# Moving the next chunk's layer norm and its transposes into the middle of the current chunk, with other PSUM banks for the small tiles

**Profile.** How to read it: one execution, slowest core, us unless ns; L and a number is a source line. 1 busy time by engine, 2 the same in 40 slices (tenths; PEclk the granted TensorE clock), 3 DMA queues, 4 the chain that set the end, 5 groups by cost and what they waited for, 6 DMA issues and landing times.

```text
span 1459.8 us, 15703 instructions; the slowest of 8 cores (1441.9 to 1459.8 us)
## 1 busy us (share of the span) xinstructions
PE 1021.4 (70%) x4896; PEld 500.1 (34%) x4896; DVE 486.6 (33%) x1095; ACT 528.5 (36%) x1062; POOL 107.2 (7%) x121
## 2 busy tenths in 40 slices
PE   1000287777787778877777877788777787778875
PEld 0000043433343333433334433334333443333432
DVE  0000233334333443333343334333334333443332
ACT  2222133343334433433333434333433334434332
POOL 2000000000000000000000000000000000000000
PEclk9555587788877887887777877877877787788787
DMA  4454100000000000000000000000000000000000
GB/s 115 136 140 140 38 11 19 29 30 29 29 30 29 29 29 26 18 20 25 29 29 29 29 30 29 30 16 14 30 29 30 29 29 29 29 30 29 15 1 29
DMA packets 17238, 53.76 MB, mean 37 GB/s; under 512 B 2756, under 2 KB 2756, under 8 KB 17158
## 3 DMA queue, kind: packets, MB, share of 16 engines
q1 hardware_dynamic: 9216, 33.56, 6.7%
q10 hardware_dynamic: 7942, 19.21, 4.7%
HBM read 35.99 MB, written 16.78 MB: 36 GB/s over the span
## 4 chain that ended last, share of the span: by engine, by line
PE 51%; ACT 15%; DVE 12%; DMA 11%; issue 9%; DVEq 1%; ACTq 1%; POOLq 0%
PE pv L607 12%; PE pal L729 8%; PE pw L729 5%; PE pq L492 4%; PE pk L407 4%; ACT L524 3%; PE pk L658 2%; PE pk L655 2%; ACT bsc L669 2%; DVE wstf L674 2%; PE pq L655 2%; PE pq L658 2%; DVE bsc L671 2%; DVE bsc L666 2%; DVE xnf L555 1%
## 5 line engine op out<-in xcount | busy, mean ns | idle before, releaser
L607 PE MATMUL pv<-wb_h,xnt_h 128*128 128x512 bf16 x512 | 188.6, 534 | 31.3 <-DVE g_h L599 31.3
L758 POOL TENSOR_TENSOR xb<-bsc,xb 128x1024 f32<-128x1024 f32 x32 | 76.7, 2398 | 839.9 <-DVE bsc L755 839.9
L729 PE MATMUL pal<-wo_h,yt_h 128*128 128x512 bf16 x256 | 114.3, 597 | 17.9 <-ACT yt_h L718 13.2
L407 PE MATMUL pv<-wv_h,xnt_h 128*128 128x512 bf16 x512 | 116.6, 381 | 0.0
L607 PEld LDWEIGHTS pv<-wb_h,xnt_h 128*128 128x128 bf16 x512 | 63.6, 129 | 143.0 <-issue 127.4
L666 DVE TENSOR_TENSOR bsc<-pq,m0r 128x512 f32<-128x512 f32 x32 | 22.1, 691 | 259.6 <-PE pq L658 259.6
L407 PE MATMUL t<-rm_h,xnt_h 128*128 128x16 bf16 x256 | 11.2, 170 | 125.7 <-DMA rb<-yt_h 125.7
L492 PE MATMUL pq<-wq_h,xnt_h 128*128 128x512 bf16 x256 | 67.1, 385 | 34.7 <-ACT wq_h L323 17.2
L711 PE MATMUL pal<-wst_h,vh_h 128*128 128x128 bf16 x128 | 18.7, 301 | 100.6 <-ACT wst_h L679 100.6
L669 ACT ACTIVATE bsc<-bsc 128x1024 f32<-128x1024 f32 x32 | 33.8, 1056 | 148.6 <-DVE bsc L666 148.6
L729 PE MATMUL pw<-wo_h,yt_h 128*128 128x512 bf16 x256 | 80.6, 445 | 4.8
(11 more groups left out here) (147 smaller groups left out, 1702.0 us busy)
## 6 DMA issues: line engine op xcount, KB each, us to landing
xb<-x SPq DMA_DIRECT2D x32, 512.0 KB, 3.6
out<-xb SPq DMA_DIRECT2D x32, 512.0 KB, 2.6
bsc<-wv ACTq DMA_DIRECT2D x4, 512.0 KB, 3.6
xb<-wv ACTq DMA_DIRECT2D x4, 512.0 KB
bsc<-wb ACTq DMA_DIRECT2D x4, 512.0 KB, 3.6
xb<-wb ACTq DMA_DIRECT2D x4, 512.0 KB
bsc<-wo ACTq DMA_DIRECT2D x4, 512.0 KB, 3.5
xb<-wo ACTq DMA_DIRECT2D x4, 512.0 KB
```

The source lines that it names most:

```text
L407: last = e.matmul(dest_ap, xnth(k), wh[:, co:co + nblk], start=(k == 0), stop=(k == KCH - 1 and extra is None))
L607: e.matmul(dst, xnth(k), T["wb_h"][:, co:co + 512], start=(k == 0), stop=False)
L729: last = e.matmul(dst, T["yt_h"][:, k * 128:(k + 1) * 128], T["wo_h"][:, co:co + 512], start=(k == 0), stop=(k == KCH - 1))
L758: E("pool", lambda e, xt=xt: e.tensor_tensor(xt[:], T["bsc"][:], xt[:], op=ALU.add), reads=[T["bsc"], xt], writes=[xt])
```

**Timings so far.**

| | before |
|---|---|
| time, median of 2 runs | 1467.36 us (1461.15 to 1473.56) |
| profiled execution: time, and span of its slowest core | 1461.58 us, 1459.8 us |
| all cores of it | 1441.9 to 1459.8 us |
| PE busy | 1021.4 us (70%) |
| ScalarE, VectorE, GpSimd busy | 528.5, 486.6, 107.2 us |
| PE's share of the chain that ended last | 51% |
| mean granted TensorE clock, that core | 0.765 |
| granted clock at 804 to 806 us, and at 812 to 814 us | 0.50, 1.00 |
| granted clock at 822 to 824, 826 to 828 and 832 to 834 us | 1.00, 0.50, 1.00 |
| PE waits at L711, L569, L607, in 10 slots | 31.5, 19.6, 9.6 us |

**Computes.**

```python
xn = layernorm(x)                                  # x: 16 x 2048 x 1024
q, k, v = xn @ Wq.T, xn @ Wk.T, xn @ Wv.T          # 8 heads of 64; v is 1024 wide
b = (q * k).sum(-1) / 8                            # one number per token and head
a = -softplus(xn @ Walpha.T + bias).sum(-1)
# log-space recurrence over time, per head:
#   ln = logaddexp(a + ln, b);  state = exp(a) * state + exp(b) * v
#   y = sum over heads of state * exp(-ln)
s = y @ Wo.T
g = silu(xn @ base_w.T + 2 * lora(xn, softmax(router(xn)).astype(bfloat16)))
out = x + s * g
```

**Modification.**

`front` is split in three. `front_ln(si+1)`, which loads the chunk after the next one and normalizes the next one, is emitted in `mid(si)` after the copies of v and before the small transposes. The eight transposes, `front_tr_mm(si+1)`, come after the carry matmuls (L699), before L711. ScalarE's two copies into `xnt_h` come after `mid(si)`, ahead of `back(si)`. Since t0 and t1 now hold the transposed chunk at that time, the transposes of `bq` and `eet` and the state update move to t1, `pq` and `pk`. The router and LoRA projection moves to the head of the slot. Unused branches are deleted.

```diff
-        def front(si):
+        def front_ln(si):
...
-            tr_batch(T["xnf"], T["xnf"], T["xnt_h"], T["xnt_h"], 0)
+        def front_tr_mm(si):
+            if si >= NS:
+                return
+            for half in range(2):
+                tp = T[tps[half]]
+                def tr4(e, half=half, tp=tp):
...
+                E("pe", tr4, reads=[T["xnf"], T["idf"]], writes=[tp])
+        def front_tr_evac(si):
+            if si >= NS:
+                return
+            for half in range(2):
+                tp = T[tps[half]]
+                co = half * 512
+                E("act", lambda e, tp=tp, co=co: e.activation(
+                    out=T["xnt_h"][:, co:co + 512], in_=tp[:], func=AF.Copy),
+                  reads=[tp], writes=[(T["xnt_h"], f"h{half}")])
 
         def mid(si):
...
+            proj_group(T["t0"][:, 0:16], T["t0"], "rm", ...)
             for part in range(2):
                 def qmm(e, part=part):
...
             proj_group(T["pk"][:], T["pk"], "wk", lambda k: k * 512, 512)
-            proj_group(T["t0"][:, 0:16], T["t0"], "rm", ...)
...
             E("dve", lambda e: e.tensor_copy(T["vh_h"][:, 512:1024], T["pv"][:, 512:1024]),
               reads=[(T["pv"], "h1")], writes=[(T["vh_h"], "h1")])
+            front_ln(si + 1)
             E("pe", lambda e: e.transpose(T["t1"][0:8, 0:128], T["av"][:], T["idf"][:]),
...
-            E("pe", lambda e: e.transpose(T["t0"][0:8, 0:128], T["bq"][:], T["idf"][:]),
-              reads=[T["bq"], T["idf"]], writes=[T["t0"]])
-            E("act", lambda e: e.activation(out=T["ebt"][:], in_=T["t0"][0:8, 0:128], func=AF.Exp),
-              reads=[T["t0"]], writes=[T["ebt"]])
+            E("pe", lambda e: e.transpose(T["t1"][0:8, 384:512], T["bq"][:], T["idf"][:]),
+              reads=[T["bq"], T["idf"]], writes=[T["t1"]])
+            E("act", lambda e: e.activation(out=T["ebt"][:], in_=T["t1"][0:8, 384:512], func=AF.Exp),
+              reads=[T["t1"]], writes=[T["ebt"]])
...
-            E("pe", lambda e: e.transpose(T["t0"][0:128, 0:8], T["eet"][:], T["id8"][:]),
-              reads=[T["eet"], T["id8"]], writes=[T["t0"]])
+            E("pe", lambda e: e.transpose(T["pq"][0:128, 0:8], T["eet"][:], T["id8"][:]),
+              reads=[T["eet"], T["id8"]], writes=[T["pq"]])
...
-            for hf, bank in [(0, "t0"), (1, "t1")]:
+            for hf, bank in [(0, "pq"), (1, "pk")]:
                 def nemm(e, hf=hf, bank=bank):
...
                 E("pe", ycar,
                   reads=[T["cwh"], nch_], writes=[T[bank]])
+            front_tr_mm(si + 1)
...
         for si in range(NS):
             mid(si)
-            front(si + 1)
+            front_tr_evac(si + 1)
             back(si)
```

More of the change, by code:

```diff
@@ L414, in proj_group @@
             E("pe", g, reads=reads, writes=[dest_res])
-        import os as _os
-        TRB = _os.environ.get("KERN_TRBATCH", "1") == "1"
-        PIPE = _os.environ.get("KERN_PIPE", "1") == "1"
         SBANKS = ("pal", "pw")
[L420 to L448, removed]
-        def front(si):
+        def front_ln(si):
             if si >= NS:
@@ L478, in front @@
               reads=[xt, T["rstd"], T["mrstd"]], writes=[T["xnf"]])
-            tr_batch(T["xnf"], T["xnf"], T["xnt_h"], T["xnt_h"], 0)
+        def front_tr_mm(si):
[4 more added lines that the diff above has]
+                def tr4(e, half=half, tp=tp):
+                    last = None
+                    for j in range(4):
+                        k = half * 4 + j
+                        last = e.transpose(tp[:, j * 128:(j + 1) * 128],
+                                           T["xnf"][:, k * 128:(k + 1) * 128], T["idf"][:])
+                    return last
+                E("pe", tr4, reads=[T["xnf"], T["idf"]], writes=[tp])
[8 more added lines that the diff above has]
+                  reads=[tp], writes=[(T["xnt_h"], f"h{half}")])
         def mid(si):
@@ L485, in mid @@
             zlast = T[f"zlast{s}"]
+            proj_group(T["t0"][:, 0:16], T["t0"], "rm", lambda k: k * 16, 16,
+                       extra=lambda e: e.matmul(T["t0"][:, 0:16], T["ones2"][:], T["rb2"][:],
+                                                start=False, stop=True),
+                       extra_reads=[T["ones2"], T["rb2"]])
             for part in range(2):
@@ L498, in mid @@
             proj_group(T["pk"][:], T["pk"], "wk", lambda k: k * 512, 512)
[L499 to L502, removed]
             proj_group(T["pal"][:], T["pal"], "wal", lambda k: k * 512, 512,
@@ L633, in mid @@
               reads=[T["cwt"]], writes=[T["cwh"]])
-            E("dve", lambda e: e.tensor_tensor(T["bmpt"][:], T["t0"][0:8, 0:128], T["ptt"][:],
+            E("dve", lambda e: e.tensor_tensor(T["bmpt"][:], T["t1"][0:8, 384:512], T["ptt"][:],
                                                op=ALU.subtract),
-              reads=[T["t0"], T["ptt"]], writes=[T["bmpt"]])
+              reads=[T["t1"], T["ptt"]], writes=[T["bmpt"]])
             E("act", lambda e: e.activation(out=T["eet"][:], in_=T["bmpt"][:], func=AF.Exp,
@@ L642, in mid @@
               reads=[T["ptt"]], writes=[T["epend"]])
-            E("pe", lambda e: e.transpose(T["t0"][0:128, 0:8], T["eet"][:], T["id8"][:]),
-              reads=[T["eet"], T["id8"]], writes=[T["t0"]])
-            E("act", lambda e: e.activation(out=T["eecol_h"][:], in_=T["t0"][:, 0:8], func=AF.Copy),
-              reads=[T["t0"]], writes=[T["eecol_h"]])
+            E("pe", lambda e: e.transpose(T["pq"][0:128, 0:8], T["eet"][:], T["id8"][:]),
+              reads=[T["eet"], T["id8"]], writes=[T["pq"]])
+            E("act", lambda e: e.activation(out=T["eecol_h"][:], in_=T["pq"][:, 0:8], func=AF.Copy),
+              reads=[T["pq"]], writes=[T["eecol_h"]])
             for hb in range(2):
@@ L764, in build_nc @@
         load_slot(0)
-        front(0)
+        front_ln(0)
+        front_tr_mm(0)
+        front_tr_evac(0)
         emit_prep()
```

**Estimate beforehand.** Small-operation chains that idle PE, and the half clock after them, were taken as the bound; +3.85 and -0.6 made about +3.2 us a slot, less 0.4 for the clock about +2.8, +88 us in all: 1555 us, range 1500 to 1590.

**Effect.** Slower: a run takes 6.7% more time than it did.

| | before | after |
|---|---|---|
| time, median | 1466.93 us | 1563.79 us |
| ratio after to before | | 1.0666, 95% interval 1.0623 to 1.0708 |
| span of the slowest core, profiled | 1459.8 us | 1561.1 us |
| PE busy | 1021.4 us | 1079.9 us |
| mean granted clock, core 3 | 0.765 | 0.779 |

The change made the kernel 97 us slower. In the profiled executions, both on core 3, 31 slots take (1546.0 - 209.9) - (1446.6 - 201.1) = 90.6 us more, 2.9 us each; the last of them has no next layer norm, and the others take more. Another 8.8 us lie ahead of the first slot's L705. Of these 3.7 us come before its transpose of av (182.87 us before, 186.55 after): the router's weights arrive last, at about 174.5 us in both kernels, and with its projection in front, q and k of slot 0 can't be made while the other weights load, as they were before (at 29.66 and 45.12 us).

The account below looks back on a forecast made before the run.

Parts of the forecast that it names:

- The delay of the copy: Ahead of the FFN product: ScalarE's copy of the transposed decay starts 3.1 us later, behind the layer norm.
- `bq` in t1: Ahead of the FFN product: the transpose of `bq` and its Exp queue between the others, about 0.75 us more a slot.
- `eet` in `pq`: `eet` in its new bank adds a round trip to ScalarE, +0.55 us a slot.
- Filling the wait: Transposes and the wait behind them, 1.44 us a slot, go into PE's 3.45 us wait for the weights.
- the router projection: At the head of the slot: hidden before, it now stands in front of q, +0.5 us a slot.
- SiLU coming earlier: The earlier SiLU gives some 0.25 us a slot back.
- The clock: Around the weights: busier PE may hold the clock up or raise it earlier; 0.4 us a slot counted back.
- A clock that stays up through the Wo product: Other side: clock up into the FFN product too, copy delayed only 1.5 us, ending near 1450 us; no separate chance.

**Why the prediction was right.**

1555 us were predicted, with a range of 1500 to 1590, and 1563.79 us were measured. The main cause of the loss is that the next chunk's layer norm was put ahead of ScalarE's copy of the transposed decay. With that one move in the kernel before, and nothing else, the time rose from 1469.5 to 1552.4 us; with the layer norm alone moved behind the gating chain in the changed kernel, it fell from 1563.8 to 1478.8 us.

**The delay of the copy: right.** The prediction said that ScalarE would reach the copy 3.1 us later, since the layer norm's Ln and Exp wait for VectorE's sums and ScalarE takes its work in order. In the trace before, the copy comes 0.37 us after the start of av's transpose (823.41 and 823.04); after, 3.12 us (883.52 and 880.40), 2.75 us later, so the term was a little too large. The Trainium skill states the rule in "TensorE: Matmul & The Clock Gate", section "Architectural detail: the array is 16× 32×32, not 1× 128×128": the queues of ScalarE and VectorE are strict first in, first out. The trace agrees: `atf` starts at 883.52 behind an Exp that starts at 883.42, though its input was there at 880.67. When only Ln, Exp and the last two VectorE steps were moved behind, the copy came after 1.00 us and the kernel took 1495.6 us; the reduce of 1.21 us on VectorE, still in place, cost nothing that shows.

**`bq` in t1: right.** About 0.75 us a slot was predicted for the transpose and the Exp that now queue between the others. With the transposes of `bq` and `eet` back in t0 the stage fell by 0.88 us. With the copy's delay the stage was to grow by 3.85 us and grew by 3.89 (3.73 to 7.62). That it fits so closely is partly luck: the delay was 0.35 us smaller than forecast, and the small steps behind it cost more, since PE now runs at half clock there (granted 0.50 from 884 to 888 us), which makes the small transposes 0.37 us each where they were 0.27. With the layer norm alone moved in the kernel before, the stage grew by 3.03 us, about 0.3 more than the copy's delay of 2.76.

**`eet` in `pq`: the term was too small.** PE waits for ScalarE's copy out of the bank that it is to write next. Predicted were 0.55 us a slot, measured 0.79.

**Filling the wait: right in kind.** The transposes run for 1.97 us inside what was a wait of 3.45 us for the weights. The two stretches from the Wo product to q and from q to v, which hold the removed transposes and the moved router projection, fell together by 1.45 us (7.59 to 6.14). Predicted were 1.44 for the transposes, less 0.5 for the router projection, and 0.25 from SiLU coming earlier, 1.19 in all; the projection left its old place between k and alpha, so its 0.5 us was counted as a cost that it wasn't. SiLU's 0.25 us doesn't show: v's projection and the wait behind it took 5.55 us before and 5.68 after. The 3.45 us themselves were never to be had: from the end of the score matmuls to L711 it is 4.53 us before and 4.57 after, because a chain over VectorE and ScalarE sets it.

**The clock: small, as predicted, but by two opposite effects.** A gain of 0.4 us a slot was counted, by judgement and not worked out. The FFN product and the Wo product took 0.34 and 0.41 us less, the score matmuls 0.38 us more, so that 0.37 us net came back; that this meets the 0.4 is luck. It is a mean over slots that differ widely. A clock that stays up through the Wo product, which the prediction named as a way to about 1450 us, did occur: in 8 of the 31 slots the product took 4.23 or 4.24 us, where none before took under 5.06. Two slots after, by windows (length, busy time and count of PE, its loads, VectorE, ScalarE, GpSimd, then the granted clock):

```profile
833.20:880.40 47.20, 37.22 (x154) 18.88 (x154) 15.17 (x35) 15.53 (x33) 3.08 (x3) 0.67 0.07 23
966.20:1006.80 40.60, 31.26 (x153) 16.22 (x154) 15.11 (x35) 15.35 (x33) 3.12 (x3) 0.79 0.07 26
```

The same work takes 47.2 us at a mean granted clock of 0.67 and 40.6 us at 0.79. In the first the clock is already at 0.50 in the score matmuls (6.09 us), in the second it is back at full as the Wo product begins (4.23 us against 6.96). In 7 of the 31 slots the score matmuls took over 6 us.

**What was left out.** 3.7 us ahead of the first slot's transpose of av weren't in the sum: the router's weights are loaded after the others, and PE's wait for them ends at 174.57 us with q and k still to be made. Nor was the last slot, which has no next layer norm but does have the small tiles in their new banks: from its transpose of av to the end of the span it is 3.3 us more. With these the account closes: 31 slots of 3.04 us are 94 us, and with 3.7 and 3.3 they are 101, by which the two profiled spans differ (1459.8 and 1561.1). The 88 us of the prediction are short of this by 13: 6 in the 31 slots, counted at 2.8 us each, and 7 in the two ends.

**What the change was worth without its flaws.** With the layer norm beside the FFN product and `bq` and `eet` in t0, which isn't needed for the next chunk before the weights' wait, the kernel took 1405.9 us against 1459.5 before. The parts nearly add up: moving the layer norm gave 85 us with the new banks and 88 us with the old ones; the banks gave 70 us and 73 us.

**What to carry to other kernels.**

Before work is moved ahead to overlap, look up which engine releases the wait behind the place where it lands, and what it does there in order. The same layer norm, some 4.5 us long, cost 83 us in all ahead of a short chain that PE stood waiting for, and nothing that shows beside the FFN product, a matmul stage of over 6 us. A wait filled with other work is worth only the work that leaves another place, not the wait. When tiles are moved to free a bank, ask of each whether the bank was needed at that time at all; two small tiles in new banks cost 70 us here. Putting back `eet` alone gave 14 us of them; `bq` alone was never put back, so its share is only argued.

**What the runs showed of the hardware.**

TensorE's granted clock falls to 1.2 GHz and comes back in each slot, and where it does decides several microseconds: the FFN product took 5.76 to 7.44 us in the 31 slots of the changed kernel, and 4.49 us in the one slot, the first of the kernel with layer norm and banks both undone, in which the granted clock was 1.00 all through it. Start to start of the weight loads for the 512-column matmuls at L600 is 0.43 us at a granted clock of 0.50. Eight such matmuls at 1.00 take 1.89 us, and with the last one's 0.38 us (as the single one at L603 shows) taken off that is 0.216 us each.

```profile
888.36 0.15 PEld L600 LDWEIGHTS pv<-wb_h,xnt_h 128*128 128x128 bf16 x1 [0.28 <-issue]
...
888.79 0.15 PEld L600 LDWEIGHTS pv<-wb_h,xnt_h 128*128 128x128 bf16 x1 [0.28 <-issue]
889.22 0.15 PEld L600 LDWEIGHTS pv<-wb_h,xnt_h 128*128 128x128 bf16 x1 [0.28 <-issue]
...
891.81 1.89 PE L600 MATMUL pv<-wb_h,xnt_h 128*128 128x512 bf16 x8
...
893.54 0.38 PE L603 MATMUL pv<-lb_h,g_h 65*128 65x512 bf16 x1
```

The Trainium skill gives 426.7 and 215.7 ns for these in "TensorE: Matmul & The Clock Gate", section "Wait — 56ns, not 53.3ns?"; the trace agrees.

Unexpected was how a shift of the waits moves the half clock between stages whose work is the same. The score matmuls took 4.56 us on average in the changed kernel, 3.81 us in each slot with the transposes of `bq` and `eet` both back in t0, 4.38 us on average with `eet`'s alone back, and 3.81 us again with half of the layer norm moved, although PE's 0.8 us wait ahead of them was still there. So their slowness in the changed kernel isn't caused by that wait. What does set it stays open. The length of the slot doesn't: it was 42.82 us both with `eet`'s bank alone back and with the layer norm alone moved in the kernel before, and the score matmuls took 4.38 and 3.91 us. In time it was worth about as much as a wait: of the 56 us between `eet`'s bank alone (1549.7 us) and both (1494.1 us), 0.88 x 31 = 27 us are the shorter chain, and the rest lies in matmul stages with the same work, the score matmuls (0.57 us a slot) and the FFN product (0.48 us) above all.
